# A mixture-of-experts layer on eight cores: 9 warm-up products for 19, and another order of VectorE's late work

## The edit

The warm-up has 9 products of zeros for 19. The scale of the down table (`root_scales(DN, ...)`) is computed before the fourth tile's `top8_halves` and not behind it, and the last three pieces of the down table are scaled and rounded behind blocks 15, 20 and 22 for 12, 16 and 19. `product(0)` and `product(1)` come before the scan for the largest entry of the up table, and `build(2)` behind `product(3)`. In `ITEMS`, the order of the late products, the two whole ones of the second chunk (2 and 3) now stand between the third and the last quarter of the first chunk; the third quarter's are made while z still runs. The scatters, the copies and `build(5)` to `build(7)` have other places, and VectorE's late loop is written out.

```diff
--- before.py
+++ after.py
@@ -212,9 +212,8 @@
         PAIR = (0, 4, 6, 2)
         SCORE_BANK = (4, 5, 0, 1)
         FOLD_BANK = (6, 7, 0, 1)
-        WARM_UP = 19
-
-        LATE_BUILDS = 5
+        WARM_UP = 9
+
         UP_BANK = (2, 3)
         DOWN_BANK = (6, 3)
         TABLE_BANK = 5
@@ -252,26 +251,29 @@
 
 
         DOWN_AFTER, TABLES_AFTER = (7, 19), 10
-        DOWN_SUM_AFTER, UP_SUM_AFTER = 2, 17
-        UP_PIECE_AFTER = (19, 20, 21, 24, 27, 29, 30, 31)
-        SCATTER_AFTER = (15, 15, 18, 19, 20, 22, 26, 28)
-        SCATTERS_AFTER_UP = (0, 0, 0, 2)
+        DOWN_SUM_AFTER, UP_SUM_AFTER = 2, 18
+        UP_PIECE_AFTER = (19, 19, 21, 22, 24, 26, 28, 29)
+        SCATTER_AFTER = (15, 15, 17, 18, 20, 21, 25, 27)
+        SCATTERS_AFTER_UP = (0, 1, 1, 0)
+        THIRD_AFTER = 28
         EXP_AFTER = 6
         H_AFTER = (1, 2)
-        DOWN_PIECE_AFTER = (3, 5, 8, 12, 16, 19)
-        UP_SQUARES_AFTER = (10, 14)
+        DOWN_PIECE_AFTER = (3, 5, 8, 15, 20, 22)
+        UP_SQUARES_AFTER = (10, 15)
         KEEP_AFTER = (16, 17, 19, 19, 21, 23)
 
 
 
         EARLY = 6
         ITEMS = [(n // 4, n % 4, range(0, NI // 2)) for n in range(EARLY)]
-        ITEMS += [(0, n, range(NI // 2 + h * NI // 4, NI // 2 + (h + 1) * NI // 4)) for h in range(2) for n in range(4)]
-        ITEMS += [(1, n, range(0, NI)) for n in (2, 3)] + [(1, n, range(NI // 2, NI)) for n in (0, 1)]
-
-        THIRD, LAST_CUT, WHOLE, ALL_WHOLE = EARLY, EARLY + 4, EARLY + 8, len(ITEMS)
+        ITEMS += [(0, n, range(NI // 2, 3 * NI // 4)) for n in range(4)]
+        ITEMS += [(1, n, range(0, NI)) for n in (2, 3)]
+        ITEMS += [(0, n, range(3 * NI // 4, NI)) for n in range(4)]
+        ITEMS += [(1, n, range(NI // 2, NI)) for n in (0, 1)]
+
+        THIRD, WHOLE, LAST_CUT, ALL_WHOLE = EARLY, EARLY + 4, EARLY + 6, len(ITEMS)
         ITEMS += [(c, e, range(0, NI)) for c in range(2, NCHUNK) for e in range(4)]
-        BUILD_AFTER = (ALL_WHOLE - 1, ALL_WHOLE + 1, ALL_WHOLE + 3)
+
 
 
         def g_part(part, k):
@@ -792,14 +794,18 @@
                 for n, at in enumerate(UP_SQUARES_AFTER):
                     if i == at:
                         table_squares(4 + n)
-                if i in UP_PIECE_AFTER:
-                    up_hi_piece(UP_PIECE_AFTER.index(i))
+                for m, at in enumerate(UP_PIECE_AFTER):
+                    if i == at:
+                        up_hi_piece(m)
                 for n, at in enumerate(KEEP_AFTER):
                     if i == at:
                         keep_late(n)
                         g_hi(n)
-
-            for k in range(EARLY, len(ITEMS)):
+                if i == THIRD_AFTER:
+                    for k in range(THIRD, WHOLE):
+                        g_hi(k)
+
+            for k in range(WHOLE, len(ITEMS)):
                 g_hi(k)
 
 
@@ -1131,9 +1137,8 @@
                     dve.wait_ge(sem("z_out"), NI // 2)
                 if k == THIRD:
                     dve.wait_ge(sem("z_out"), 3 * NI // 4)
-                if k == LAST_CUT:
+                if k == WHOLE:
                     dve.wait_ge(sem("z_out"), NI)
-                if k == WHOLE:
                     dve.wait_ge(sem("emb_lo"), NDOWN)
                 if before(k) >= 0:
                     dve.wait_ge(sem("g_hi"), before(k) + 1)
@@ -1191,13 +1196,13 @@
             hidden(6)
             top8_best(2)
             hidden(7)
-            top8_halves(3)
             link = chained("dn_chain")
             dve.wait_ge(sem("e_summed"), 1)
             root_scales(DN, 1, link, bank(TABLE_SUM_BANK[0])[:, 0:1])
             link(dve.tensor_scalar(col(Z_IN), col(pw + DN), 1.0 / (X_SCALE * W_SCALE), None, ALU.mult))
             link(dve.tensor_scalar(col(PROB), col(rp + DN), 16 / P_SCALE, None, ALU.mult))
             dve.sem_inc(sem("dn_scales"), 1)
+            top8_halves(3)
             top8_pairs(3)
             top8_best(3)
             ranks()
@@ -1218,61 +1223,84 @@
             link(dve.scalar_tensor_tensor(col(MLP_OUT), col(MLP_OUT), 8 / W_SCALE, col(pw + WD_), ALU.mult, ALU.mult))
             add_mlp(0)
             build(1)
+            product(0)
+            product(1)
             largest_of_up(2)
             dve.wait_ge(sem("up_largest"), 2)
             dve.tensor_tensor(col(SQUARES + 6, 2), col(SQUARES + 6, 2), col(SQUARES + 6, 2), ALU.mult).then_inc(sem("up_largest"), 1)
             dve.wait_ge(sem("up_largest"), 3)
             dve.wait_ge(sem("squares"), 9)
             dve.tensor_reduce(col(mx + UP), col(SQUARES + 4, 4), AX_X, ALU.add).then_inc(sem("upw_squared"), 1)
-            build(2)
-            product(0)
-            product(1)
+            product(2)
+            g_lo(0)
             link = chained("upw_chain")
             dve.wait_ge(sem("e_summed"), 2)
             root_scales(UP, 1, link, bank(TABLE_SUM_BANK[1])[:, 0:1])
             link(dve.tensor_scalar(col(EXP_OUT), col(pw + DN), 1.0 / 16, None, ALU.mult))
             link(dve.scalar_tensor_tensor(col(EXP_OUT), col(EXP_OUT), 1.0 / W_SCALE, col(pw + UP), ALU.mult, ALU.mult))
             dve.sem_inc(sem("upw_scales"), 1)
-            product(2)
-            g_lo(0)
             product(3)
             g_lo(1)
+            build(2)
             build(3)
             up_lo_piece(0)
-            up_lo_piece(1)
             g_lo(2)
             product(4)
             g_lo(3)
+            up_lo_piece(1)
+            add_mlp(1)
             product(5)
-            add_mlp(1)
             up_lo_piece(2)
             build(4)
+            g_lo(4)
             up_lo_piece(3)
-            g_lo(4)
+            for k in range(THIRD, WHOLE - 1):
+                product(k)
             g_lo(5)
+            product(WHOLE - 1)
             up_lo_piece(4)
             up_lo_piece(5)
-            product(6)
-            product(7)
-            product(8)
-            product(9)
-            g_lo(6)
-            g_lo(7)
+            build(5)
+            for k in range(THIRD, WHOLE):
+                g_lo(k)
+            product(10)
+            product(11)
             up_lo_piece(6)
-            g_lo(8)
-            g_lo(9)
             up_lo_piece(7)
-            for k in range(LAST_CUT, len(ITEMS)):
-                product(k)
-                if k not in (LAST_CUT, ALL_WHOLE):
-                    g_lo(k - 1)
-                if k == ALL_WHOLE - 1:
-                    g_lo(k)
-                if k in BUILD_AFTER:
-                    build(LATE_BUILDS + BUILD_AFTER.index(k))
-                if k in (ALL_WHOLE + 1, ALL_WHOLE + 5):
-                    finish(ITEMS[k][0] - 2)
-            g_lo(len(ITEMS) - 1)
+            product(12)
+            product(13)
+            g_lo(10)
+            g_lo(11)
+            g_lo(12)
+            product(14)
+            g_lo(13)
+            product(15)
+            g_lo(14)
+            product(16)
+            g_lo(15)
+            product(17)
+            g_lo(16)
+            g_lo(17)
+            product(18)
+            product(19)
+            g_lo(18)
+            build(6)
+            finish(0)
+            product(20)
+            g_lo(19)
+            product(21)
+            g_lo(20)
+            build(7)
+            product(22)
+            g_lo(21)
+            product(23)
+            g_lo(22)
+            finish(1)
+            product(24)
+            g_lo(23)
+            product(25)
+            g_lo(24)
+            g_lo(25)
             finish(NCHUNK - 2)
             finish(NCHUNK - 1)
```

## What the kernel has to compute

```python
x = x + attn(layernorm(x))          # linear attention in chunks of 64, decaying state; then W_read, alpha
x = x + ffn(layernorm(x))

# ffn: hidden_states (t, 256)
q = hidden_states @ Wq.T            # 2 x 4 heads x 64
sim = einsum('pbthn,hkpn->pbthk', q, keys)              # 128 keys in each half
sx, ix = top_k(sim[0], 8);  sy, iy = top_k(sim[1], 8)
all_scores = sx[..., :, None] + sy[..., None, :]
all_indices = ix[..., :, None] * 128 + iy[..., None, :] # clipped to 4096 experts
scores, pk = top_k(all_scores, 8)
indices = take_along_axis(all_indices, pk)
w = einsum('btd,bthkd->bthk', hidden_states, down_embed[indices])
w = silu(w) * softmax(scores)
experts_states = einsum('bthk,bthkd->btd', w, up_embed[indices])
mlp = silu(hidden_states @ Wg.T) * (hidden_states @ Wu.T) @ Wd.T
return mlp + experts_states
```

## The kernel as it stood

| | |
|---|---|
| measured time, median of 3 runs (lowest, highest) | 207.24 us (199.08, 207.44) |
| the profiled execution's own time | 201.68 us |
| its span, slowest core (all eight) | 199.9 us (192.8 to 199.9) |
| busy: TensorE, VectorE, ScalarE, GpSimd | 88%, 76%, 61%, 19% |

### Its profile

How to read it: one execution, slowest core, us unless ns; L and a number is a source line. 1 busy time by engine, 2 the same in 40 slices (tenths; PEclk the granted TensorE clock), 3 DMA queues, 4 the chain that set the end, 5 groups by cost and what they waited for, 6 DMA issues and landing times.

```text
span 199.9 us, 3334 instructions; the slowest of 8 cores (192.8 to 199.9 us)
## 1 busy us (share of the span) xinstructions
PE 176.1 (88%) x1218; PEld 118.0 (59%) x1218; DVE 151.7 (76%) x383; ACT 122.1 (61%) x170; POOL 37.1 (19%) x25
## 2 busy tenths in 40 slices
PE   7599979799999949999854999999949599799994
PEld 2298855344444414844523875556837489799883
DVE  0725986889999999937998587965999998977100
ACT  2279686899999949479956756969343214233000
POOL 0040000001998923142440120000000000000000
PEclk9999999999999995899998899999997969999999
DMA  4799997099500110001301011010000210200000
GB/s 123 207 314 328 348 318 272 24 293 287 244 2 14 52 39 3 0 0 31 79 22 31 0 27 28 15 43 0 0 0 3 53 36 21 80 26 3 26 3 26
DMA packets 6209, 17.11 MB, mean 86 GB/s; under 512 B 1584, under 2 KB 2992, under 8 KB 4784
## 3 DMA queue, kind: packets, MB, share of 16 engines
q1 hardware_dynamic: 5760, 16.10, 26.1%
q10 hardware_dynamic: 432, 0.79, 1.3%
HBM read 13.73 MB, written 0.52 MB: 71 GB/s over the span
## 4 chain that ended last, share of the span: by engine, by line
PE 30%; DVE 22%; ACT 8%; issue 6%; DVEq 0%; ACTq 0%
PE psum L362 15%; PE psum L568 11%; DVE one_hot L1117 5%; ACT embs L604 4%; PE psum L554 4%; DVE late L1144 3%; DVE scaled L1144 2%; ACT zone L731 2%; DVE embs L306 2%; DVE small L1113 2%; DVE small L1108 1%; ACT scaled L604 1%; DVE small L855 1%; DVE small L1003 1%; DVE small L1006 1%
## 5 line engine op out<-in xcount | busy, mean ns | idle before, releaser
L362 PE MATMUL psum<-small,embs 128*128 128x512 f16 x192 | 46.4, 395 | 3.7 <-ACT zone L731 3.7
L568 PE MATMUL psum<-embs 128*128 128x256 f16 x320 | 43.8, 283 | 3.2 <-issue 3.2
L568 PEld LDWEIGHTS psum<-embs 128*128 128x128 f16 x320 | 32.0, 101 | 8.3 <-issue 3.7
L362 PEld LDWEIGHTS psum<-small,embs 128*128 128x128 f16 x192 | 18.6, 100 | 26.0 <-ACT zone L731 5.3
L731 ACT ACTIVATE zone<-psum,small 128x512 f32<-128x512 f32 x32 | 21.2, 687 | 10.1 <-PE psum L362 10.1
L554 PE MATMUL psum<-one_hot 128*128 128x128 f16 x256 | 18.8, 230 | 6.6 <-ACT late L604 3.9
L1296 POOL TENSOR_TENSOR embs<-scaled,embs 128x1024 f16<-128x1024 f32 x8 | 17.6, 2201 | 32.9 <-ACT embs L604 25.4
L554 PEld LDWEIGHTS psum<-one_hot 128*128 128x128 f16 x256 | 17.8, 117 | 9.4 <-issue 5.0
L604 ACT ACTIVATE embs<-scaled 128x1024 f16<-128x1024 f32 x14 | 14.8, 1058 | 13.5 <-DVE scaled L1144 13.3
L604 ACT ACTIVATE embs<-late 128x512 f16<-128x512 f32 (+2 forms) x20 | 12.2, 629 | 17.1 <-DVE late L1144 16.3
L362 PE MATMUL psum<-small,late 128*128 128x512 f16 x96 | 20.9, 379 | 0.0
(11 more groups left out here) (148 smaller groups left out, 267.5 us busy)
## 6 DMA issues: line engine op xcount, KB each, us to landing
embs<-in_down SPq DMA_DIRECT2D x4, 1024.0 KB, 23.3
embs<-in_up SPq DMA_DIRECT2D x4, 1024.0 KB, 12.4
one_hot<-small SPq DMA_DIRECT2D x32, 64.0 KB, 2.0
zone<-in_wg SPq DMA_DIRECT2D x1, 1024.0 KB, 12.1
zone<-in_wu SPq DMA_DIRECT2D x1, 1024.0 KB, 14.0
zone<-in_wd SPq DMA_DIRECT2D x1, 1024.0 KB, 15.7
zone<-in_wq SPq DMA_DIRECT2D x1, 512.0 KB, 9.9
late<-small SPq DMA_DIRECT2D x16, 32.0 KB, 1.9
```

What stands on the lines that cost most here:

```text
L362: last = pe.matmul(dst, stat(s, k), mov(m, k), start=(n == 0), stop=(n == 3 * ks - 1))
L568: last = pe.matmul(bank(UP_BANK[c % 2])[:, 0:D], g_s[:, c % 2, m, i, :], up_w(w, i), start=(i == 0 and (m, w) == HALVES[0]), stop=(i == NI ...
```

## On the chip

Faster: a run takes 3.7% less time than it did.

The changed kernel's profiled execution took 191.57 us for 201.68 us, with a span of 189.8 us on its slowest core for 199.9 us. Paired with the kernel before on the same chip its time is 0.9631 of it (95% interval 0.9521 to 0.9741), some 7.4 us less. The plain medians of ten runs, 206.38 and 207.06 us, hide this: in seven of the changed kernel's ten executions one die or both ran at a granted clock near 0.85, where it takes 205.6 to 207.5 us, and the ratio leaves such executions out.

What follows compares the result with a forecast made beforehand. In-order engines bound it, the one holding the end changing by stage, TensorE busy 88%. Gains of 4, 4 and 2 us (10) less 2.5 give 7.5 off 201.7, about 194; predicted 195 us, 188 to 203.

Steps and rivals of the forecast that it cites:

- The first products: Before the third scatter: products ahead of the up table's scan cut TensorE's 3.9 us wait for a copy; 4 us gained.
- The down table's scale: Gate stage: scale ahead of the fourth tile's top-8 step saves up to 3.0 us plus some clock; taken as 4 us.
- The late part: Last projection, where TensorE waited 3.2 us: half-length products made before the end of z gain 2 us.
- VectorE is the next limit: From 75 to 180 us: VectorE's work is unchanged, and a shorter z leaves little of its some 15 us idle.
- The nine warm-up products: Kernel start: nine end near 5.1 us at the slow pace, making TensorE some 3 us later at the attention.
- The first scores then run slow: Attention start: after two folds and the transposes, the first scores also run at the slow pace; within the 3 us.
- Passed on: From the attention to the end: 2.5 us of the 3 us later start reaches the kernel's end.

## Review

### Why the prediction was right, and where its steps were not

The prediction said that TensorE's waits in three places go or shrink, that a shorter warm-up costs part of it, and that the kernel comes out 7.5 us faster, at about 194 or 195 us, between 188 and 203. It came out at 0.963 of the time before in one set of runs and 0.955 in another, 7.4 and 9 us, with 191.5 to 193.1 us where the granted clock was 0.97 to 1.00 on every core. Direction and size hold, and so does the main cause: TensorE waits less for results of VectorE and ScalarE, which takes 6.4 us off the stretch from the first scatter to the MLP's second down product and 3.9 us off the one from the first block of z to the table transposes, and its clock no longer falls to 0.5 behind the wait for the down table's scale. Of all stages together the median core won 8.6 us (185.5 to 177.0 us from the first fold of the attention's weights to the last product). The sum hit in part by luck, because errors of its terms stood against each other. Stage by stage, as medians of the cores:

- **The first products, taken as 4 us.** The step was under-sized. From the first scatter to the MLP's second down product the time fell from 15.8 to 9.4 us, by 6.4. The reason given, that the first two products of silu(z) and the weights come before the scan of the up table, was only a part of the mechanism. By itself this move costs time: with the scale moved in both kernels and on one chip, it took the stage from 12.2 to 15.5 us and the kernel from 0.9966 to 1.0176 of the time before. The waits for ScalarE's copy and for the sum of the up table's squares, 2.0 and 0.5 us, became one of 4.0 us for the sum, which came later by the same move. With the sum and the scatters placed to match, and the next build moved back, the stage took 13.1 us, since ScalarE had a piece of the down table to round (2.2 us) ahead of the copy, and the whole kernel was no faster than before (200.15 and 201.24 us beside 200.3 to 201.9). In the changed kernel with the pieces alone put back, TensorE waited 1.9 us for the copy again. So the gain is one of a set of places that fit each other, and none of the parts that ran alone on the kernel before carried it. Of the rest, from 13.1 to 9.4 us, only this wait is traced to an edit, the place of the pieces.
- **The down table's scale, taken as 4 us.** The mechanism held. The table transposes came 3.9 us sooner after the first z; with the scale alone put back in the changed kernel they came 2.8 us later, TensorE waited 3.1 us for ScalarE again, and 48 products behind it took 6.84 us for 5.40. At the first scatter 2.4 us of the 3.9 were left, since the stretch from the transposes to it grew by 1.5. At the end the scale's place is worth 2.0% (0.9757 for 0.9553 of before), 4 us of the slowest core, but only 1.0 us of the median core. In the profiled execution the difference lies in the clock: two of eight cores, the slowest among them, took 25.1 us from the first z to the transposes for a median of 23.5, and 24.7 us for the last two chunks of tokens, where the others took 23.0. The scale moved alone in the kernel before gave 0.9966, on a chip whose clock was 0.81 to 0.84 in the stages ahead, where the scale was ready in time at either place.
- **The late part, taken as 2 us.** From the first up projection to the third chunk it is 5.6 us shorter (31.5 for 37.1), but the z stage ahead, into which VectorE's work moved, is 3.3 us longer (28.1 for 24.8). The net is 2.3 us. The row that the 3.2 us of waiting came from names no engine as its cause ("issue"), so that this wait is one for VectorE or ScalarE was assumed. That VectorE is the next limit fits the last point below; its idle time from 75 to 180 us, taken as some 15 us, adds up to 16.7.
- **The nine warm-up products, taken as 3 us at the attention and 2.5 us passed on to the end.** The first half held, a little smaller: at 9 products the first fold took 2.07 us for 1.13, the transposes 1.83 for 1.04, and the attention started 2.2 us later after the first fold. "The first scores then run slow" did not hold on the slowest core, where the second fold was back at 1.03 us and the scores took 4.51 us as before; elsewhere the scores took 4.94 at most. "Passed on" is the step that failed. With 19 products in the changed kernel the median core won 2.4 us by the similarities (the products behind the attention) and ended 0.6 us sooner, and the profiled execution was slower, 194.2 us for 191.5.
- **What took it.** With the earlier start two operations of VectorE fell into operations of GpSimd and took 3.17 and 3.15 us for 1.28 and 1.22; at 9 products two others were held, by 1.4 us together. ScalarE and the last blocks of z then waited, and the up projection came 30.3 us after the MLP's second down product for 28.1. The traces show these two holds on seven cores of eight, and one of them with another operation on the eighth, but no run takes the collision away alone. Behind that, the wait ahead of the third chunk was 1.9 us for 0.5 to 0.9, and in three cores of eight the clock fell after it, which made the last two chunks 24.7 us for 23.0. The time is that of the slowest core, so it pays this in full. That core also won only 0.7 us by the similarities: its weights landed late, at 10.45 us, and its transposes and second fold ran slow in spite of the 19 products.

The medians won 8.6 us and the slowest core of the profiled executions 10.1 (199.9 to 189.8). A part of the difference is the clock again: that core of the kernel before took 26.3 us from the first z to the transposes, where the median was 24.6.

The Trainium skill, SBUF — State Buffer, section "Who interferes with whom", says that an instruction of VectorE with two inputs in SBUF contends with one of GpSimd that reads SBUF, and calls this an exclusive lock. The traces agree: both inputs of the two held operations lie in SBUF, and each ended 1.1 us after GpSimd's, while GpSimd's own took 2.48 and 2.35 us for 2.15 undisturbed.

The Trainium skill, TensorE: Matmul & The Clock Gate, section "Wait — 56ns, not 53.3ns?", gives 426.7 ns from start to start for a product of 512 columns at 1.2 GHz. The first warm-up products, 0.43 us apart in the profile of the kernel before, agree: that is the lower level, and nine of them end (at 5.3 us in the changed kernel) before the first at the upper one (after 6 us in the kernel before). The granted clock that the profile states for these first 5 us is 1.00 all the same, so there the level shows in the pace alone.

What stays open: what the place of the down pieces is worth at the full clock, since the run with them put back had a clock of 0.83 to 0.85 on nearly every core and showed 1.0006; why a wait of 1.9 to 2.6 us cost the clock in some cores and not in others; and the late order by itself, which was not tried on the kernel before. The 2.3 us for it rest on stages, not on a run that undoes it alone.

### What to carry to other kernels

When a result is moved ahead on an engine that works in order, look for who waits for what it was moved past: here waits of 2.0 and 0.5 us turned into one of 4.0 us at the next consumer, and the time came free only in the kernel where the sum, the scatters and ScalarE's pieces had moved with it. Judge a core-parallel kernel by the waits of all its cores: a wait of 1.9 us ahead of the third chunk was followed by 1.7 us more in some of them and by nothing in others, and the slowest one counts. And before one change is called better or worse by some per cent, see that the granted clock of the early stages is the same in both.

### What was not expected of the hardware

- The changed kernel took 0.9553 of the time before on a chip that granted it 0.97 to 0.99. With the down pieces put back it took 1.0006, later on the same chip, which then granted 0.83 to 0.85 on nearly every core, with TensorE busy 93% of the span. How much of this is the clock and how much the pieces is not shown.
- One chip granted 0.81 and 0.84 in the attention and gate stages of a kernel that had 1.00 there on another, with the same work: 36.0 us for 33.3 from the first similarities to the first z. The kernel before was not slower for it (197.9 to 200.8 us beside 200.3 to 201.9), and there the transposes followed the first z after 20.1 us for 24.6, with the scale at its old place.
- A start 2.4 us later cost 0.6 us at the end of the median core. With the earlier start VectorE's operations of 1.2 and 1.3 us began 0.3 and 0.4 us behind one of GpSimd and took 3.2 us.
